# Where VectorE does the residual: ahead of the next batch's row maxima, or behind the first of them

**Profile.** One profiled execution on the slowest core, in us unless ns is written; L12 is line 12 of the kernel. 1 busy time (PEld: TensorE's weight loads), 2 busy tenths in 40 slices (PEclk: granted clock), 3 DMA queues, 4 the chain that ended last, 5 costly groups with the idle time before them and its releaser, 6 DMA issues. The chain is left out here.

```text
span 2871.0 us, 73949 instructions
## 1 busy us (share of the span) xinstructions
PE 2629.1 (92%) x25846; PEld 1932.8 (67%) x25846; DVE 1725.2 (60%) x7896; ACT 1536.1 (54%) x3185; POOL 959.3 (33%) x1827
## 2 busy tenths in 40 slices
PE   5799999999999999999999999999999998699965
PEld 4577777777777777777777777777777775355532
DVE  5366666666666666666666666666666665211133
ACT  1466666666666666666666666666666654111100
POOL 4244344443443344334433333443333332000000
PEclk8799999999999999999999999999999997799988
DMA  4333333333333333333333333333333321699989
GB/s 106 86 98 101 99 98 99 100 100 100 99 99 97 99 99 100 99 99 99 99 100 98 98 99 94 100 100 97 96 99 99 100 82 40 210 314 318 297 249 286
DMA packets 380049, 355.56 MB, mean 124 GB/s; under 512 B 37820, under 2 KB 345021, under 8 KB 379678
## 3 DMA queue, kind: packets, MB, share of 16 engines
q1 hardware_dynamic: 342310, 292.68, 36.5%
q10 hardware_dynamic: 37368, 58.15, 6.5%
HBM read 194.45 MB, written 40.30 MB: 82 GB/s over the span
## 5 line engine op out<-in xcount | busy, mean ns | idle before, releaser
L1006 DVE CUSTOM_DVE_ANT_0 ps<-ps,late 128x325 f32<-128x325 f32 (+2 forms) x2304 | 748.4, 397 | 7.9 <-PE ps L484 4.0
L731 ACT ACTIVATE prob<-ps 128x590 f32<-128x590 f32 x768 | 493.1, 660 | 144.7 <-PE ps L510 140.3
L441 PE MATMUL ps<-window_w,xp 108*98 108x193 f32 x2304 | 501.2, 336 | 0.6 <-DVE window_w L963 0.6
L484 PE MATMUL ps<-kst,qst 99*128 99x325 bf16 (+2 forms) x2304 | 330.6, 253 | 38.7 <-DVE negmax L1006 31.4
L441 PEld LDWEIGHTS ps<-window_w,xp 108*98 108x98 f32 x2304 | 337.3, 166 | 4.3 <-issue 1.7
L484 PEld LDWEIGHTS ps<-kst,qst 99*128 99x128 bf16 (+1 forms) x2304 | 199.5, 106 | 184.4 <-DVE negmax L1006 136.7
L1006 DVE DVE_READ_ACCUMULATOR2_ANT negmax<- 128x1 f32 (+1 forms) x2304 | 320.9, 139 | 0.0
L525 PE MATMUL ps<-prob,vaug 128*32 128x324 f32 (+2 forms) x4608 | 286.2, 340 | 0.0
L684 PE MATMUL ps<-xt,wqk 97*128 97x324 f32 (+1 forms) x768 | 251.6, 451 | 1.7 <-ACT xt L731 1.7
L1198 POOL TENSOR_TENSOR rot<-by 128x324 f32<-128x324 f32 x64 | 56.2, 878 | 560.9 <-DVE by L1105 560.9
L731 ACT ACTIVATE xp<-xw 108x1764 f32<-108x1764 f32 x64 | 221.2, 3456 | 0.0
(11 more groups left out here) (227 smaller groups left out, 5808.8 us busy)
## 6 DMA issues: line engine op xcount, KB each, us to landing
xw<-in_x_dram SPq DMA_DIRECT2D x384, 189.0 KB
qst<-part SPq DMA_DIRECT2D x768, 60.8 KB
w<-in_L_ffn_fc_weight_dram ACTq DMA_DIRECT2D x32, 1152.0 KB, 10.4
kst<-part SPq DMA_DIRECT2D x384, 81.0 KB
w<-in_L_ffn_fc_weight_dram SPq DMA_DIRECT2D x32, 768.0 KB, 8.2
h_held<-h_new SPq DMA_DIRECT2D x64, 288.0 KB, 3.7
kst<-part SPq DMA_DIRECT2D x768, 20.2 KB
w<-in_L_ffn_fc_weight_dram SPq DMA_DIRECT2D x64, 192.0 KB, 10.3
```

The source lines that it names most:

```text
L441: mm = pe.matmul(ps[0:TILE, BK7, half * (D + 1):(half + 1) * (D + 1)], xp[:, q, TILE * half:TILE * (half + 1)], window_w[:, q, :], start=( ...
L484: mm = pe.matmul(ps[0:nq, bk, col:col + keys], qst[i][0:MAX_ROW, h, q0:q0 + nq], kst[i][0:MAX_ROW, h, 0:keys], start=True, stop=True)
L731: return nc.scalar.activation(out_, in_, f, **kw)
L1006: last = dve.tensor_tensor_reduce(out=ps[0:nq, bk, col:col + keys], in0=ps[0:nq, bk, col:col + keys], in1=late[0:nq, gone:gone + keys], sc ...
```

**Old kernel.**

| what | value |
|---|---|
| median of 3 runs | 2869.64 us (2865.58 to 2873.95) |
| the profiled execution | 2872.74 us, span 2871.0 us |
| TensorE matmul busy | 2629.1 us (92%) |
| VectorE busy | 1725.2 us (60%) |
| ScalarE busy | 1536.1 us (54%) |
| GpSimd busy | 959.3 us (33%) |
| row maxima on VectorE (L1006), 2304 instructions | 748.4 us, 397 ns each |
| reading their accumulators, 2304 | 320.9 us, 139 ns each |
| one step, from one residual store (1277.83) to the next (1314.43) | 36.6 us |
| granted TensorE clock, mean | 0.965 |

**Task.**

```python
h = tokens(x)                                   # (64, 196, 192), layer-normalised patches times W
h = concatenate([h, txt], axis=1)               # (64, 324, 192)
h = h + attention(layernorm(h))                 # 12 heads of 16, causal, rotary, a sink column
h = h + soft_moe(layernorm(h))                  # 64 slots, combine and dispatch softmax

# attention, per head
att = q @ k.T * scale                           # 324 x 324, causal mask, sink column in front
att = softmax(att)[..., 1:]
y = (att @ v) @ W_proj + b_proj                 # then * rezero, and the residual
```

**Modification.** The residual and the statistics of batch b, until now the last work of VectorE in step b, become a function that is called in step b + 1, behind the row maximum of head 0 and ahead of that of head 1. The waits inside it are the same.

```diff
+                    def residual(b):
+
+                        proj_mm.wait(dve, b)
+                        held.wait(dve, b)
+                        h_out.wait(dve, b - 1)
+                        dve.tensor_tensor(h1[0:TILE, 0:2], ps[0:TILE, BK5, 0:2 * D].rearrange("p (t d) -> p t d", t=2),
+                                          h_held[0:TILE, 0:2], ALU.add)
+                        dve.tensor_tensor(h1[:, 2], ps[:, BK7, 0:D], h_held[:, 2], ALU.add).then_inc(h1_ready.sem, 1)
+                        beta_ready.wait(dve, b - 1, apart=True)
+                        dve.drain()
+                        norm_stats(h1, bn2, mv2).then_inc(ln2_ready.sem, 1)
+
                     def step(b, i):
                         moe, att, front = has(b - 1), has(b), has(b + 2)
                         for h in range(NH):
...
                                 last.then_inc(max_ready.sem, 1)
+                            if moe and h == 0:
+                                residual(b - 1)
                             if moe and h == 1:
...
                             last.then_inc(rope_ready.sem, 1)
-                        if att:
-                            proj_mm.wait(dve, b)
-                            held.wait(dve, b)
-                            h_out.wait(dve, b - 1)
-                            dve.tensor_tensor(h1[0:TILE, 0:2], ps[0:TILE, BK5, 0:2 * D].rearrange("p (t d) -> p t d", t=2),
-                                              h_held[0:TILE, 0:2], ALU.add)
-                            dve.tensor_tensor(h1[:, 2], ps[:, BK7, 0:D], h_held[:, 2], ALU.add).then_inc(h1_ready.sem, 1)
-                            beta_ready.wait(dve, b - 1, apart=True)
-                            dve.drain()
-                            norm_stats(h1, bn2, mv2).then_inc(ln2_ready.sem, 1)
```

**Effect.** Change in run time: +1.4%.

The changed kernel takes 2912.95 us, median of 4 runs (2905.0 to 2918.3), against 2871.24 us for the kernel before, timed beside it. The ratio is 1.014, with a 95% interval of 1.0124 to 1.0156: some 40 us slower. The profiled execution took 2905.0 us, its span is 2903.1 us. It was forecast slower, but by 20 us and at most to 2908.

The account below looks back on a forecast made before the run. The prediction took VectorE to bound the kernel at the boundary between two batches. It added 17 us for VectorE's late start and 3 us for SyncE's later loads, 2869.6 + 20 = 2890 us, range 2875 to 2908.

Parts of the forecast that it names:

- VectorE bounds the first pass, so a late start moves the step: At the batch boundary VectorE works almost without a gap through the twelve maxima; what moves this run moves the step.
- The late start is 0.27 us, 17 us in the sum: VectorE's run, now waiting for head 0's scores, starts at about 1277.25, not 1276.98; over 64 boundaries 17 us.
- The embedding matmuls, which wait for the residual, lose at most 0.1 us: Embedding matmuls, ahead of head 2's scores, wait for the residual's end at 1279.1, near their start at 1279.28.
- SyncE's 1.3 us mostly fit, 3 us in the sum: SyncE's next loads come 1.3 us later behind the residual, mostly absorbed; 3 us added for steps where transfers run late.
- The way out at no loss, a wait further on that swallows the 0.27 us: A later wait, for instance exponentials held by TensorE, absorbs the delay; time stays 2870 us; chance of within 0.3%: 0.18.

**Why the prediction had the side right and the size wrong.**

**The main cause.** The residual behind the first maximum releases SyncE 1.36 us later in every step (2.40 us after the start of head 0's scores, where it was 1.04). SyncE issues its transfers in a fixed order, and 20 us later that delay reaches the load of batch b + 2's text tokens (96 KB, a third of `h_new`), which had no such slack: the first norm's statistics on VectorE waited for it in 20 of 44 steps before and in all of them after, and through the normalised tokens `xhat` TensorE's transposes are late. With SyncE alone released that much later, and VectorE's order as before, the kernel was 1.29% slower (37 us), nearly all of the 1.4% that the change costs. With the text load issued some 3 us earlier in the changed kernel its loss shrank to 0.64%; with both the late release and the early text load in the kernel before, the time was that of the early text load alone (0.9976 against 0.9971 of the kernel before), so the late release costs time only through the text. With only the residual put back in its old place, and the statistics left behind the first maximum, the kernel took 2871.82 us, as long as before.

The second, partly hidden cause is VectorE's late start: 25 us (1.0064 / 0.9976), seen between two kernels that both have the early text load and the late release, one with the new order on VectorE and one with the old.

**VectorE bounds the first pass, so a late start moves the step: right.** The 0.41 us by which the last maximum started later came out as 0.41 us at the first exponential, and, with the text out of the way, as 25 us in the time.

**The late start is 0.27 us, 17 us in the sum: too small.** It was taken from the residual's old start to the modelled end of the scores. VectorE's first instruction began 0.15 us behind that end (the scores begin, run 0.42 us, and the maximum starts 0.57 us after their start in the mean), while in the old order it had begun with the residual 0.20 us after the scores' start. The start moved by 0.37 us and the last maximum by 0.41, so 26 us where 17 were summed, and 25 were measured.

**The embedding matmuls, which wait for the residual, lose at most 0.1 us: right.** They start 2.52 us after the scores of head 0, where it was 2.50.

**SyncE's 1.3 us mostly fit, 3 us in the sum: this is the step that failed.** The prediction had SyncE's next loads 1.3 us later and mostly absorbed, and added 3 us for the steps in which they are not. The delay itself was foreseen to a tenth, but the slack was read at the wrong transfer. The prediction looked at the last operand copy, 4.9 us ahead of the scores that need it, and that slack is real: their issue ended 1.2 us later at no cost, once the text load was out of the way. The text load, some 11 us earlier in the same queue, was not looked at. In the kernel before it was issued 20.76 us after the scores and landed at 23.07 in the mean, and in the steps that did not wait for it the statistics began at 22.95. In the mean that is no slack at all, and the kernel before gives 8 us back when the load alone goes earlier. Where 3 us were summed, the late release alone measured 37 us; on top of VectorE's late start it makes up the rest of the 40, and taking the late text out of the changed kernel gave 22 us back.

**The way out at no loss, a wait further on that swallows the 0.27 us: it did not happen for VectorE's start, but something near it did.** The two losses overlap. Measured from the kernel before with the early text load, the new order on VectorE with the text early costs 27 us (1.0064 / 0.9971), SyncE's late release with the text in its old place 45 us (1.0129 / 0.9971, of which the kernel before already pays 8), and both together 49 us (1.014 / 0.9971) and not 72. With SyncE late and the text in its old place, VectorE's new order adds no more than the spread of the runs (2912.95 us against 2910.37). So a step is nearly as long as the later of the two paths makes it, and the path through SyncE is the longer one.

The Trainium skill, in "DMA: Bandwidth & Descriptors", section "Anatomy of one DMA — SWDGE (gpsimd) path", says that DMA engines do not wait on semaphores and that a wait happens on the issuing sequencer, before it dispatches the transfer. The trace agrees: in the changed kernel SyncE stood for 231.5 us in 43 steps before the store of `h1` (203.9 us in 44 steps before), and its later transfers moved with the store's 1.36 us, the text load by 1.30. The same page's "Rules for kernel authors" advises to issue a DMA early and wait for it late, and the 8 us of the early text load alone are a case of it.

**What to carry to other kernels.**

When a change delays the event that releases a queue of transfers, follow the delay down the whole queue and look at the slack of each transfer, above all of one that is already waited for now and then; the last one in the queue need not be the one that is needed first. Here a row with a wait in 20 of 44 steps stood for a slack of about zero in the mean, and of a further delay of 1.36 us some 0.56 us a step went into the time. Two late paths that meet again do not add, so take the size of each with the other taken away: by the differences of the changed kernel's steps the text was worth 0.21 us of 0.62, and by itself, with only SyncE released late, it was worth 0.56.

**What the runs showed that was not expected.**

- A VectorE instruction released by three matmuls that take 0.42 us began 0.57 us after the first had started, 0.15 us behind their modelled end; the residual had begun 0.04 us behind that of the projection (which runs from 1274.82 for 2.12 us, with the residual at 1276.98, at the boundary read). Why the two differ was not tried.
- The text load of 96 KB took 1.9 us to land, in the median over the run, in both the kernel before and the changed one, and 2.3 us in the changed kernel with the load moved in among the operand copies. The earlier place made it slower and the kernel faster.
- TensorE's waits for the transfer of the row maxima (`qst<-mt`) grew by more than a third (29.9 us between 600 and 2200 us to 44.7 and 41.4 in the two kernels of the old order with SyncE released late), and the time did not follow: the second of these, with the early text load, was 6 us faster than the kernel before.
